# Attention and feed-forward kernel: unused matmuls at the start, the causal triangle by GpSimd, and a reordered end

**Trace summary.** The page is one execution under the profiler, slowest core; times in us unless marked ns, Lnnn a source line. Parts: engine busy times, 40 slices in busy tenths (PEclk is TensorE's granted clock), DMA queues, the critical chain, the costliest instruction groups (busy, mean ns, idle before and its releaser), DMA issues.

```text
span 371.8 us, 6499 instructions
## 1 busy us (share of the span) xinstructions
PE 325.0 (87%) x2287; PEld 221.7 (60%) x2287; DVE 244.9 (66%) x610; ACT 210.5 (57%) x619; POOL 99.3 (27%) x110
## 2 busy tenths in 40 slices
PE   2867999998998999979988995988799999999655
PEld 1326898664665555444535662765487777887554
DVE  5787775785998777734504650347868967785755
ACT  1287895273344555547674432333667586677983
POOL 3425571110600000001030140040467535634300
PEclk9999999999998999999999997999999999999986
DMA  7670000076964000064020001110100000000001
GB/s 214 211 204 2 2 0 2 11 256 176 298 185 110 3 2 2 0 223 124 3 78 1 2 28 51 49 28 3 50 15 15 0 3 0 3 0 3 0 2 56
DMA packets 21558, 22.44 MB, mean 60 GB/s; under 512 B 3575, under 2 KB 18327, under 8 KB 21527
## 3 DMA queue, kind: packets, MB, share of 16 engines
q1 hardware_dynamic: 19718, 19.93, 17.9%
q0 software_dynamic: 512, 1.05, 0.9%
q10 hardware_dynamic: 1296, 1.05, 0.9%
HBM read 14.22 MB, written 7.60 MB: 59 GB/s over the span
## 4 chain that ended last, share of the span: by engine, by line
PE 51%; DVE 25%; issue 7%; DMA 6%; ACT 5%; POOL 4%; SPq 0%; POOLq 0%; DVEq 0%; ACTq 0%
PE PS L1204 42%; DVE mB L780 7%; PE PS L1247 5%; ACT big L1033 4%; DMA big<-scr_x 2%; DVE big L639 2%; POOL scr_x L531 2%; DVE XN L584 1%; DVE big L601 1%; DMA scr_x<-XN,pos 1%; DVE stats L573 1%; DVE mraw L593 1%; DMA big<-in_A_WkT 1%; DVE big L977 1%; POOL rstd L476 1%
## 5 line engine op out<-in xcount | busy, mean ns | idle before, releaser
L1204 PE MATMUL PS<-big 128*128 128x128 f32 (+10 forms) x592 | 98.6, 314 | 7.2 <-issue 2.1
L1204 PEld LDWEIGHTS PS<-big 128*128 128x128 f32 (+3 forms) x592 | 60.4, 153 | 41.5 <-ACT big L1141 13.1
L1007 ACT ACTIVATE big<-PS 128x1280 f32<-128x1280 f32 (+2 forms) x44 | 40.9, 934 | 47.6 <-PE PS L1247 29.7
L488 POOL TENSOR_TENSOR big<-big,urec 128x1024 f32<-128x1024 f32 x24 | 45.6, 1900 | 64.1 <-DVE urec L632 44.6
L1033 ACT ACTIVATE big<-big 128x154 f32<-128x154 f32 x192 | 60.4, 319 | 3.4 <-DVE big L639 2.9
L1141 ACT ACTIVATE big<-PS 128x1024 f32<-128x1024 f32 (+3 forms) x64 | 42.7, 703 | 27.2 <-PE PS L1204 26.9
L780 DVE TENSOR_REDUCE mB<-PS 128x2 f32<-128x256 f32 (+5 forms) x90 | 50.8, 623 | 9.2 <-PE PS L1204 8.5
L1204 PE MATMUL PS<-cstb 128*128 128x128 bf16 x256 | 49.3, 220 | 0.0
L476 POOL TENSOR_TENSOR rstd<-ve,minus_half 128x4 f32<-128x4 f32 (+2 forms) x13 | 13.1, 1011 | 130.0 <-DVE ve L579 130.0
L1204 PE MATMUL PS<-kkC,XT 128*128 128x462 f32 (+1 forms) x96 | 36.2, 512 | 2.6 <-DVE big L639 2.6
L1033 ACT ACTIVATION_READ_ACCUMULATOR big<-big 128x1 f32 x192 | 36.4, 189 | 0.0
(11 more groups left out here) (174 smaller groups left out, 442.4 us busy)
## 6 DMA issues: line engine op xcount, KB each, us to landing
scr_qk<-big SPq DMA_DIRECT2D x12, 384.0 KB, 3.6
big<-scr_qk SPq DMA_DIRECT2D x16, 288.0 KB
big<-in_wv SPq DMA_DIRECT2D x1, 2048.0 KB, 9.7
scr_x<-zrow SPq DMA_DIRECT2D x2, 448.0 KB, 6.8
big<-scr_x SPq DMA_DIRECT2D x2, 448.0 KB, 4.2
scr_y<-big SPq DMA_DIRECT2D x2, 448.0 KB, 2.9
X<-in_x ACTq DMA_DIRECT2D x2, 256.0 KB, 3.5
big<-in_A_WoT ACTq DMA_DIRECT2D x1, 512.0 KB, 4.5
```

The source lines that it names most:

```text
L488: pool.tensor_tensor(pn[:, 0:GH * P].rearrange("p (h k) -> p h k", h=GH), Pt[u % 3][:, :, 0:KM], r.to_broadcast([P, GH, KM]), ALU.mult).th ...
L1007: return act.activation(dst, src, ACT.Copy, scale=scale)
L1204: return pe.matmul(o, lhsT, rhs, start=start, stop=stop)
```

**Old kernel.**

- median of three runs: 375.71 us (374.18 to 377.11)
- profiled execution, its own time: 373.66 us
- its span in the trace: 371.8 us
- TensorE matmuls, busy: 325.0 us (87%)
- VectorE busy: 244.9 us (66%)
- ScalarE busy: 210.5 us (57%)
- GpSimd busy: 99.3 us (27%)
- mask matmuls (bf16, 128x128), both uses: 256 of 0.220 us
- TensorE and VectorE in the chain that ended last: 51% and 25%

**Computes.**

```python
x = x + _L0_xattn_ref(_layernorm(x), ctx, ctx, ...)   # A: 8 heads of 4, masked keys, 154 keys
x = x + _L0_ffn_ref(_layernorm(x), ...)               # B: causal attention, 16 heads of 8; then 4 experts, top 1
x = x + _L1_xattn_ref(_layernorm(x), ctx, mask, ...)  # C: 16 heads of 64, 154 keys
x = x + _L1_ffn_ref(_layernorm(x), ...)               # D, below

def _attn(x, ...):            # inside B
    ...
    scores = jnp.einsum('bqhd,bkhd->bhqk', q, k) / jnp.sqrt(jnp.float32(D))
    causal = jnp.tril(jnp.ones((T, T), dtype=bool))
    scores = jnp.where(causal, scores, jnp.float32(-1e+30))
    p = jax.nn.softmax(scores, axis=-1)
    y = jnp.einsum('bhqk,bkhd->bqhd', p, v).reshape(B, T, C)
    return y @ proj_w

def _L1_ffn_ref(x, Win, bin_, W1, b1, W2, b2, Wout, bout):   # M = 64, INNER = 16
    s = jnp.einsum('btd,dm->btm', x, Win) + bin_
    h = jax.nn.relu(s[..., None] * W1 + b1)
    g = jnp.einsum('btmh,mh->btm', h, W2) + b2
    return jnp.einsum('btm,md->btd', g, Wout) + bout
```

**Change tried.**

- Start: `onesb` is set first by GpSimd, and TensorE runs 11 matmuls of 512 bf16 columns on it that nobody reads (`hold_clock`), then 1 and 2 more around the first queries and 8 more at unit 2 of block A.
- Attention, first sequence: the mask matmul goes; GpSimd zeroes the triangle in `PTb` after the exponential by `affine_select`, 32 in all, and the values wait for that (`st_masked`) instead of for the exponential.
- End: the last unit's weights are turned, and the rows of the second part too, ahead of the values of the unit before it. The seventh tile's relus are summed by TensorE with `WW`, as the eighth's were; VectorE sums two tiles in the second part, not three. ScalarE's relus, VectorE's sums and the stores have another order.

```diff
--- before.py
+++ after.py
@@ -281,6 +281,7 @@
         ld_a, ld_wq, ld_wo, ld_mask, ld_vec, ld_cst, ld_rows, ld_c, ld_b, ld_moe, ld_d = (sem(n) for n in (
             "ld_a", "ld_wq", "ld_wo", "ld_mask", "ld_vec", "ld_cst", "ld_rows", "ld_c", "ld_b", "ld_moe", "ld_d"))
         zeroed = sem("zeroed")
+        onesb_ready = sem("onesb_ready")
         zeroedC = sem("zeroedC")
         LNS = ("a", "u", "b", "m", "c", "d")
         ln_var = {n: sem(f"ln_var_{n}") for n in LNS}
@@ -313,7 +314,7 @@
         m_turned = sem("m_turned")
         m_part = [sem(f"m_part{b}") for b in range(B)]
         m_ready = [sem(f"m_ready{b}") for b in range(B)]
-        st_mm, st_exp, av_step, yg_ready = sem("st_mm"), sem("st_exp"), sem("av_step"), sem("yg_ready")
+        st_mm, st_exp, st_masked, av_step, yg_ready = sem("st_mm"), sem("st_exp"), sem("st_masked"), sem("av_step"), sem("yg_ready")
         y_turned, y_norm, yT_mm, yT_ready, proj_mm, attn_added = (sem(n) for n in (
             "y_turned", "y_norm", "yT_mm", "yT_ready", "proj_mm", "attn_added"))
         logit_mm, routed = sem("logit_mm"), sem("routed")
@@ -342,19 +343,21 @@
         T_BANK = {"A": 4, "C": 3}
         OUT_BANK = {"A": 7, "C": 6}
         SHIFTS = {"A": 2, "C": 3}
-        Z_OWN, Z_CTX, Z_EARLY, Z_WOUT, Z_SLOT, Z_ALL = 1, 2, 6, 7, 9, 16 + SLOTS
+        Z_OWN, Z_CTX, Z_EARLY, Z_WOUT, Z_SLOT, Z_ALL = 1, 2, 5, 6, 8, 15 + SLOTS
 
 
         PARTS = ((0, QT), (QT, NT - 1), (NT - 1, NT))
         S_BANK = (7, 1, 0)
-        PIECES = (((0, 2), 2), ((2, 4), 3), ((7, 8), 6), ((4, 6), 4), ((6, 7), 5))
-        PART_PIECES = ((0, 1), (3, 4), (2,))
-        LAST = 2
+        SUM_PARTS = ((0, QT), (QT, NT - 2))
+        PIECES = (((0, 2), 2), ((2, 4), 3), ((6, 7), 5), ((7, 8), 6), ((4, 6), 4))
+        SUM_PIECES = ((0, 1), (4,))
+        DIRECT = {1: 2, 2: 3}
         J_JOIN = GH - 2
         J_FIRST = 2
-        J_EARLY1 = 4
-        J_EARLY = 6
-        J_SUM = 6
+        J_EARLY1 = 6
+        J_EARLY = 4
+        J_LATE = 7
+        J_DIRECT = 3
         Y_BANK = (4, 5, 6, 4)
         M_TURN = 32 + 1
         M_MERGE = 32 + 6
@@ -418,6 +421,7 @@
                 sp.dma_start(wout2[64 * j:64 * j + 64, :], i["D_Wout"]).then_inc(ld_d, 16)
 
             sp.wait_ge(tile_mm["A"], NT)
+            sp.wait_ge(onesb_ready, 1)
             for b in range(B):
                 sp.dma_start(ks[b][SPLIT:SHIFT].rearrange("r h t -> r (h t)").rearrange("r (n p) -> r n p", p=P),
                              onesb[0:3].unsqueeze(1).to_broadcast([3, HB * T // P, P])).then_inc(ones_ready, 16)
@@ -460,10 +464,10 @@
 
         @block.gpsimd
         def _(pool):
+            pool.memset(onesb[:], 1.0).then_inc(onesb_ready, 1)
             pool.memset(zeroA, 0.0).then_inc(zeroed, 1)
             pool.memset(ctxT[:, :, KEYS:KPAD], 0.0).then_inc(zeroed, 1)
             pool.memset(minus_half[:], -0.5).then_inc(zeroed, 1)
-            pool.memset(onesb[:], 1.0).then_inc(zeroed, 1)
             for r in range(2):
                 pool.memset(PN[r][:, GH * P:BLK * P], 0.0).then_inc(zeroed, 1)
             pool.wait_ge(zeroed, Z_EARLY)
@@ -536,6 +540,13 @@
                 for t in tiles:
                     pool.indirect_dma_start(XN[:, QT * b + t, :], None, scr_y[b],
                                             bass.IndirectOffsetOnAxis(ap=pos[:, b, t:t + 1], axis=0)).then_inc(gathered[b], 16)
+
+            for n in range(2 * 16):
+                s, pair = divmod(n, 2)
+                slot = 4 * (s % 2) + 2 * pair
+                pool.wait_ge(st_exp, n + 1)
+                pool.affine_select(PTb[:, slot:slot + 2, 0:P], PTb[:, slot:slot + 2, 0:P], [[0, 2], [1, P]], ALU.is_ge, 0.0,
+                                   base=0, channel_multiplier=-1).then_inc(st_masked, 1)
 
             ln_rsqrt("m", (0,))
             scatter(0)
@@ -961,7 +972,7 @@
                 def part(i):
                     i.then_inc(inner_ready, 1)
 
-                c = slice(PARTS[b][0] * P, PARTS[b][1] * P)
+                c = slice(SUM_PARTS[b][0] * P, SUM_PARTS[b][1] * P)
                 for j in js:
                     n = (GH + 1) * b + j
                     w2 = vec[:, V_W2 + j:V_W2 + j + 1]
@@ -976,8 +987,8 @@
                         dve.wait_ge(inner_ready, n - 1 if j < J_JOIN else n + 1)
                         part(dve.scalar_tensor_tensor(o, RJ[:, j, c], w2, o, ALU.mult, ALU.add))
 
-            def add_last(b):
-                for k in PART_PIECES[b]:
+            def add_last(pieces):
+                for k in pieces:
                     (lo, hi), bank = PIECES[k]
                     dve.wait_ge(ffn_mm, k + 1)
                     dve.tensor_tensor(X[:, lo:hi, :], PS[:, bank, 0:(hi - lo) * D].rearrange("p (t d) -> p t d", d=D),
@@ -987,18 +998,16 @@
             ln_stats("d", X, 1, lambda: dve.wait_ge(tile_added["C"], NT - 1), PARTS[1])
             sum_inner(0, range(1))
             ln_apply("d", X, XN, 1, PARTS[1])
-            sum_inner(0, range(1, J_SUM))
+            sum_inner(0, range(1, GH))
             add_tile("C", NT - 1)
             ln_stats("d", X, 2, lambda: dve.wait_ge(tile_added["C"], NT), PARTS[2])
             ln_apply("d", X, XN, 2, PARTS[2])
-            sum_inner(0, range(J_SUM, GH))
             dve.wait_ge(ln_norm["d"], NT)
             x_plus(1, cbias[:])
             sum_inner(1, range(2))
-            add_last(0)
+            add_last((0, 1))
             sum_inner(1, range(2, GH))
-            add_last(2)
-            add_last(1)
+            add_last((2, 3, 4))
 
 
         @block.scalar
@@ -1189,12 +1198,14 @@
             units("C", {U_LNC - 1: lambda: ln_out("c", XT, seqs=(1,)), U_LND: lambda: ln_d_out(0),
                         2 * NT - 1: first_inner, 2 * NT: lambda: inner_units(0, range(J_FIRST, J_EARLY))})
             ln_d_out(1)
+            inner_units(0, range(J_EARLY, J_LATE))
             inner_input(1)
-            inner_units(0, range(J_EARLY, GH))
+            inner_units(0, range(J_LATE, GH))
             inner_units(1, range(J_EARLY1))
             ln_d_out(2)
+            inner_units(1, range(J_EARLY1, GH - 1))
             inner_input(2)
-            inner_units(1, range(J_EARLY1, GH))
+            inner_units(1, range(GH - 1, GH))
             inner_units(2, range(GH))
 
 
@@ -1202,6 +1213,11 @@
         def _(pe):
             def mm(o, lhsT, rhs, start=True, stop=True):
                 return pe.matmul(o, lhsT, rhs, start=start, stop=stop)
+
+            def hold_clock(bank, n):
+                for _ in range(n):
+                    mm(PS[:, bank, :].rearrange("p (a n) -> p a n", a=4), onesb[:],
+                       onesb[:].unsqueeze(1).to_broadcast([P, 4, P]))
 
             def turn(name, src, seqs=range(B)):
 
@@ -1259,6 +1275,9 @@
                         for g in range(4):
                             r = slice(32 * g, 32 * g + 32)
                             mm(PS[:, g, 0:2 * KEYS], Q4[r, b, t * P:t * P + P], K4[r, b]).then_inc(scores_mm["A"], 1)
+                    if u == 2:
+                        pe.wait_ge(q4_ready, B)
+                        hold_clock(OUT_BANK["A"], 8)
                     if u >= 4:
                         weigh_values("A", u - 4, vwAm, vwAr)
                     if 2 <= u <= NT + 1:
@@ -1284,9 +1303,15 @@
                             mm(o, XT[:, b, t * P:t * P + P], kk[:, b, at:at + w]).then_inc(scores_mm["C"], 1)
                     if u in scored:
                         scored[u]()
+                    if u == n_u + 1:
+                        turn_weights("C", u - 2)
+                        turn_d(1)
+                        weigh_values("C", u - 3, vwm, vwr)
+                        inner_input(1)
+                        continue
                     if u >= 3:
                         weigh_values("C", u - 3, vwm, vwr)
-                    if 2 <= u <= n_u + 1:
+                    if 2 <= u <= n_u:
                         turn_weights("C", u - 2)
                     if u in between:
                         between[u]()
@@ -1361,6 +1386,8 @@
                             q = mm(PS[:, bank, t * P:t * P + P], HC2[:, i, t * P:t * P + P], aqkv[:, 4, :])
                     q.then_inc(preC_mm, 1)
 
+            pe.wait_ge(onesb_ready, 1)
+            hold_clock(6, 11)
             pe.wait_ge(zeroed, Z_CTX)
             pe.wait_ge(ld_a, 32)
             mm(PS[:, 0, 0:B * KEYS], wk4, ctxT[:, :, 0:KEYS]).then_inc(k4_mm, 1)
@@ -1368,7 +1395,9 @@
             pe.wait_ge(ld_wq, 16)
             pe.transpose(PS[:, 1, 0:HA * HDA], wqA, ident[0:HA * HDA, 0:HA * HDA]).then_inc(wq_mm, 1)
             turn("a", XN, (0,))
+            hold_clock(6, 1)
             queries_A(0)
+            hold_clock(6, 2)
             pe.wait_ge(k4_ready, 2)
 
             def first_gap():
@@ -1454,7 +1483,10 @@
 
                 bg, kt = divmod(s, QT)
                 b, g = divmod(bg, 4)
-                pe.wait_ge(st_exp, 2 * s + 2)
+                if s < 16:
+                    pe.wait_ge(st_masked, 2 * s + 2)
```

(36 more changed lines are left out.)

**Outcome.** The kernel now needs 2.6% less time.

The changed kernel takes 366.1 us (median of 4 runs, 365.17 to 367.68), the kernel before 376.09 us beside it (374.18 to 377.11): ratio 0.974 (95% interval 0.969 to 0.980). Repeated with more runs it took 366.18 us against 375.48 us: ratio 0.974 (0.971 to 0.978), 9.3 us. The profiled execution of after took 365.86 us, its span 363.8 us, 8.0 us shorter than the span before.

A forecast was written before the change was run, and what follows sets the result against it. It placed all three changes on the path that sets the end, with TensorE bounding the first sequence's attention: 375.7 - 2.0 (start) - 2.0 (triangle) - 3.2 (end) = 368.5 us, range 365.5 to 372.5.

The forecast's parts named there:

- 2.0 us at the start: First chain: dummy matmuls bring TensorE to full speed by 8 us; queries give 0.95 us, turns and scores about as much.
- 2.0 us in the first sequence's attention: Triangle, where TensorE bounds: 64 mask matmuls go, 3.8 us; the last three or four steps give back about 0.5 us each.
- 3.2 us at the end: End: last unit turned first, last tile about 1 us sooner; VectorE's last sum before relus; final matmuls near 364.5 us.
- the 0.6 us estimated: First sequence's attention: GpSimd's time for 256 elements, estimated from 0.54 us for 208.
- The rival: First attention: select well over 1 us, sixteen steps wait 0.8 us each; 13 lost against 9 gained, 380 us; slower 0.05.
- The first: End: turned first, the last unit's copy overlaps the other unit's values; last tile complete about 1 us sooner.
- The second: End: VectorE has 256 instead of 384 columns in the second part, so its last sum no longer follows the relus.

**Why the prediction was right, and which of its terms were off.**

The prediction said 368.5 us, 7.2 us less than before, from three gains: 2.0 us at the start, 2.0 us in the first sequence's attention and 3.2 us at the end. Measured were 366.1 us, 9 to 10 us less. The main cause is the reordered end: with the old end put back alone the kernel took 371.57 us instead of 366.1 us, which is 5.5 us by medians and 3.6 us by the ratios to the kernel before (the two were not run side by side). Next come eight unused matmuls in block A, 2.0 us, and the mask matmuls, 1.5 to 2.1 us of their stage. Two of the three work partly through the clock: TensorE has work where it stood idle before, and the granted clock stayed up there. That the total came near is partly luck: the start gave less than forecast for the reason given, and a gain that the prediction did not name stands in its place.

**Start: full speed came too late.** The step was that the unused matmuls bring TensorE to full speed by 8 us, so that the turns, the queries and the first scores run faster. In none of the six profiles with them did the queries: they took 2.04 to 2.05 us, as without. Why stays open. TensorE idles for 1.06 to 2.44 us between the last unused matmul and its first transfer, but in the two profiles with 1.13 and 1.32 us of this the first pair of real matmuls ran at full speed and the clock had fallen again by the queries. What did get faster lies behind the queries: four matmuls that took 3.78 us before took 1.98 us in five of the six profiles, and then TensorE waited over 1 us for VectorE. From the first real matmul to the first unit's turn the kernel took 21.0 us without the fourteen early unused matmuls (in the profile of before and in that of the changed kernel without any) and 19.2 to 20.7 us with them: 0.3 to 1.8 us for the 2.0 us forecast.

What the prediction left out is the other use of such matmuls, the eight in the gap of block A's third unit, for which it set down no gain. Without any, TensorE waits 2.6 us there, and in one profile its granted clock was 0.50 from 29.8 to 40 us; with those eight alone removed the kernel took 368.14 us instead of 366.18 us, and the mean granted clock was 0.967 to 0.972 in all six executions instead of 0.977 to 0.981 in five of six. The profiled execution of before kept its clock through the same 2.6 us gap, so its page did not show the loss; that its executions with a mean clock of 0.958 to 0.967 had it is likely, but no trace of them shows it.

**Attention: right, and for the reason given.** The step was that 64 mask matmuls less save 3.8 us, and that GpSimd's select gives part of it back: net 2 us. The stage is 1.5 to 2.1 us shorter. The select took 0.41 us, under the 0.6 us estimated, and TensorE's weight loads waited 3.2 us for it in eight waits; part of the rest is a new wait that the prediction did not name, 3.1 us for VectorE's maxima (1.0 us with the masks). The rival, a select of well over 1 us that would make the kernel slower, did not happen.

**End: the direction right, the size too small.** The step had two parts: that the last tile is complete about 1 us sooner, and that VectorE's sums on 256 instead of 384 columns end before the relus; together 3.2 us. The first came as forecast. The last tile is complete 11.5 us behind the last unit's normalisation before and 10.6 us in the new order where the clock holds. The second was too small. From the last tile to the end it takes 15.2 us before and 11.2 us now: 4.0 us. The sums did stop being last: the final `wout` matmuls waited for them before and follow the relus' matmuls now. But in the old order TensorE is also almost idle for over 4 us before the final matmuls and then does them at a granted clock of 0.50 (eight in 2.08 us instead of 1.16 us), while in the new order it has work there. From the last unit's normalisation to the end the new order takes 21.7 to 21.9 us where the clock holds, against 26.7 us before and 28.0 us with the old end put back, whose profile has one more clock fall. In the first profile of the changed kernel the gain was 3.6 us, as that execution had a clock fall at 344 us.

The Trainium skill, "TensorE: Matmul & The Clock Gate", section "Why this matters for your kernels", says to leave no long idle gaps between bursts of matmuls lest the clock drops. Of the three profiles with the 2.60 us gap left open, the granted clock fell to 0.50 in two and stayed at 1.00 in one; in the five with it filled it stayed at 1.00 there. The same page, section "What's actually happening", says that the number of slow matmuls at the start varies between runs of one kernel. The traces agree: after the same eleven unused matmuls the first real pair took 1.37 us in one execution and 0.76 us in another.

**What to carry to other kernels.**

Where TensorE's clock matters, look for waits like the 2.6 us here ahead of dense work, not only for the start: matmuls that nobody reads, put in a gap that another engine's work ends, delayed nothing and were worth 2 us here, more than fourteen at the start; real work moved into such a gap, as at this kernel's end, does both. Behind the start, the longest such wait of all eight profiles is still there: TensorE waits 2.8 to 3.0 us for a load of the experts' rows, and the granted clock is 0.50 behind it each time (in the first profile of the changed kernel from 221.9 to 228.8 us):

```profile
220.93 0.66 PE L1560 MATMUL PS<-cst,big 128*128 128x128 f32 x4 [2.91 <-DMA big<-scr_x]
```

No run tried to fill that one. Compare several executions before reading a clock dip as the kernel's: the falls near 118 us and near 345 us came and went between executions of the same code. And when the longest engine is relieved of work, look at what it will wait for next: here the maxima and the select took back about half of the 3.8 us.

**What the runs showed of the hardware.**

- The granted clock fell behind a wait of 2.6 us in two kernels' profiles and not in the kernel before with the same 2.6 us. Behind the 2.8 to 3.0 us for the experts' rows it fell in all eight profiles; behind waits of 2.17 to 2.44 us near 250 us it fell in two of eight, and behind those of 2.16 to 2.25 us near 345 us in two of eight.
- At the start the record and the durations disagree: in the profiles of before and after the granted clock reads 1.00 up to 14 us, while a 512-column f32 pair takes 2.05 us, as at half speed, instead of 1.10 us later; in the repeated profile the record shows 0.50 from 8 to 18 us, with the same 2.05 us. At the start trust the durations.
- A select by GpSimd on two blocks of 128 columns of f32 took 0.41 us, about a quarter less than a multiplication of 208 columns with a broadcast operand (0.54 us).
- The same 448 KB load of rows from device memory landed after 5.0 us in the profile of before, where it was on the path that set the end, and after 3.4 to 3.6 us in the other seven.
